# K turned by VectorE in blocks and put in order through DRAM, in a fused gated cross-attention kernel

**Trace summary.** How to read it: one execution, slowest core, us unless ns; L and a number is a source line. 1 busy time by engine, 2 the same in 40 slices (tenths; PEclk the granted TensorE clock), 3 DMA queues, 4 the chain that set the end, 5 groups by cost and what they waited for, 6 DMA issues and landing times.

```text
span 1636.6 us, 32348 instructions
## 1 busy us (share of the span) xinstructions
PE 1575.1 (96%) x9420; PEld 1391.4 (85%) x9420; DVE 1195.8 (73%) x2355; ACT 901.1 (55%) x3415; POOL 660.9 (40%) x613
## 2 busy tenths in 40 slices
PE   5899999999999999999999999999999987799998
PEld 5888888888888888888888888888888875688886
DVE  5576676767878787877778777787877775597765
ACT  3554656555555555555555565556565554455443
POOL 4353544444444444544545454444444443300000
PEclk8999999999999999999999999999999998999999
DMA  4455555555565555556555555566555554411111
GB/s 163 146 176 165 175 172 168 172 174 174 174 197 170 173 171 171 173 165 193 190 175 166 179 167 174 165 192 194 165 189 166 165 167 152 142 41 45 45 45 30
DMA packets 260167, 254.56 MB, mean 156 GB/s; under 512 B 30944, under 2 KB 178656, under 8 KB 260064
## 3 DMA queue, kind: packets, MB, share of 16 engines
q1 hardware_dynamic: 240624, 219.12, 44.2%
q10 hardware_dynamic: 19440, 34.15, 5.6%
HBM read 177.08 MB, written 76.09 MB: 155 GB/s over the span
## 4 chain that ended last, share of the span: by engine, by line
PE 82%; DVE 7%; DMA 3%; issue 2%; POOL 2%; SPq 2%; ACT 1%; DVEq 0%; POOLq 0%; ACTq 0%
PE ps_kv L1520 8%; PE ps_kv L1521 8%; PE ps_kv L1522 8%; PE ps_q L1520 7%; PE ps_q L1522 7%; PE ps_q L1521 7%; PE ps_y L1520 7%; PE ps_y L1521 7%; PE ps_y L1522 6%; PE ps_s L1566 6%; PE ps_o L1520 3%; PE ps_o L1521 2%; PE ps_o L1522 2%; PE ps_kv L1540 1%; PE ps_tq L1527 1%
## 5 line engine op out<-in xcount | busy, mean ns | idle before, releaser
L668 POOL TENSOR_TENSOR w_lo<-raw,w_hi 128x512 fp32r<-128x512 f32 x316 | 406.9, 1293 | 246.4 <-ACT w_hi L749 246.2
L1520 PE MATMUL ps_kv<-w_hi,kvt_hi 128*128 128x256 f32 x1032 | 300.6, 291 | 9.2 <-DVE work L1015 9.2
L663 POOL TENSOR_TENSOR ssq<-ssq,half 128x4 f32<-128x4 f32 x128 | 140.7, 1099 | 399.7 <-DVE ssq L989 399.7
L1521 PE MATMUL ps_kv<-w_lo,kvt_hi 128*128 128x256 f32 x1032 | 295.1, 286 | 0.0
L1522 PE MATMUL ps_kv<-w_hi,kvt_lo 128*128 128x256 f32 x1032 | 294.9, 286 | 0.0
L770 ACT ACTIVATE parts<-ps_o 128x512 fp32r<-128x512 f32 x128 | 76.5, 598 | 339.2 <-PE ps_o L1522 331.9
L794 ACT ACTIVATE ps_tp<-ps_s,nmax 128x128 f32<-128x128 f32 x512 | 173.7, 339 | 89.5 <-DVE nmax L1034 89.5
L1520 PE MATMUL ps_y<-w_hi,parts 128*128 128x512 f32 x512 | 207.9, 406 | 10.2 <-DVE parts L1010 5.8
L1520 PEld LDWEIGHTS ps_kv<-w_hi,kvt_hi 128*128 128x128 f32 x1032 | 200.0, 194 | 13.1 <-DVE work L1015 10.2
L1520 PE MATMUL ps_q<-w_hi,kvt_hi 128*128 128x512 f32 x504 | 209.6, 416 | 1.3 <-DVE kvt_lo L985 0.7
L1521 PE MATMUL ps_y<-w_lo,parts 128*128 128x512 f32 x512 | 204.7, 400 | 0.0
(11 more groups left out here) (339 smaller groups left out, 3455.0 us busy)
## 6 DMA issues: line engine op xcount, KB each, us to landing
raw<-in_L_xattn_Wq SPq DMA_DIRECT2D x128, 256.0 KB, 3.1
q_scratch<-work ACTq DMA_DIRECT2D x128, 256.0 KB, 2.4
work<-q_scratch SPq DMA_DIRECT2D x512, 64.0 KB, 2.1
raw<-in_L_xattn_Wo SPq DMA_DIRECT2D x128, 256.0 KB, 3.1
p_scratch<-work SPq DMA_DIRECT2D x128, 256.0 KB, 2.0
work<-p_scratch SPq DMA_DIRECT2D x512, 64.0 KB, 2.2
raw<-in_L_xattn_Wk SPq DMA_DIRECT2D x30, 256.0 KB, 3.1
raw<-in_L_xattn_Wv SPq DMA_DIRECT2D x30, 256.0 KB, 2.9
```

The costliest lines, as they stand in the source:

```text
L663: pow_ = lambda out, a, n: nc.gpsimd.tensor_tensor(out, a, half[:, 0:n], ALU.pow)
L668: nc.gpsimd.tensor_tensor(piece_home(w_lo, it, j), raw_piece(it, j), as_fp32(piece_home(w_hi, it, j)), ALU.subtract).then_inc(w_lo_set, 1)
L1520: mm(out, a_hi_, b_hi_, start=k == 0, stop=False)
L1521: mm(out, a_hi_, b_lo_, start=False, stop=False)
```

**Old kernel.**

| | before |
|---|---|
| median of 3 runs | 1633.59 us (1632.84 to 1634.32) |
| profiled execution: its own time, its span | 1638.42 us, 1636.6 us |
| TensorE (PE) busy | 1575.1 us, 96% |
| VectorE (DVE) busy | 1195.8 us, 73% |
| ScalarE (ACT) busy | 901.1 us, 55% |
| GpSimd (POOL) busy | 660.9 us, 40% |
| mean granted TensorE clock | 0.983 |
| DMA queue q1 (SyncE's) and q10 (ScalarE's) | 44.2% and 5.6% of 16 engines' span |
| store of Q's or P's blocks, issue to landing | 2.4 and 2.0 us |
| one of four loads of them, issue to landing | 2.1 and 2.2 us |
| share of TensorE in the chain that ended last | 82% |

**Task.**

```python
kv = jnp.concatenate([context, latents], axis=1)          # (32, 128, 512)
q = rms_norm((latents @ Wq).reshape(...), q_norm_w)       # 32 heads of 128
k = rms_norm((kv @ Wk).reshape(...), k_norm_w)            # 8 KV heads of 128
v = (kv @ Wv).reshape(...)
scores = jnp.einsum('bhgqd,bhkd->bhgqk', qg, k) / sqrt(128)
out = softmax(scores) @ v
x = x + tanh(g_xattn) * (out @ Wo)
x = x + tanh(g_ffn) * moe(layernorm(x))
```

**Change tried.** The four transposes of K on TensorE are left out except for the first four K tiles. In place of them VectorE scales K inside its PSUM bank, turns it in 32 x 32 blocks into the SBUF tile that held the scaled K, SyncE writes that tile to DRAM and reads it back in order into K^T with four transfers, and VectorE multiplies K^T by its weight in place. The scale stands in the next unit, in front of the scale of P, where it stood at the end of its own unit; the weight is applied at the end of units 0 to 3. ScalarE, which uses the same SBUF tile for its squares, now waits for the store of the tile before. K^T is laid out with its 128 rows split in four runs of 32, 128 elements apart, in one tile.

```diff
-        kT = kT_all.rearrange("p (c b h k) -> p c b h k", c=CELLS, h=2, b=NB)
+        kT = kT_all.rearrange("p (c i b h k) -> p c i b h k", c=CELLS, i=4, h=2, b=NB)
+        k_blocks = khat_all
...
+            def put_k(turned, cell):
+                sp.wait_ge(k_blk, turned)
+                sp.dma_start(k_dram[cell], k_blocks).then_inc(k_out, 16)
+
+            def get_k(turned, cell):
+                sp.wait_ge(k_out, turned * 16)
+                for j in range(4):
+                    src = k_dram[cell].rearrange("(i k) (j x) -> j k i x", i=4, j=4)
+                    sp.dma_start(kT_all[j * 32:(j + 1) * 32, cell * 512:(cell + 1) * 512].rearrange("k (i x) -> k i x", i=4),
+                                 src[j]).then_inc(k_in, 16)
...
+                if read:
+                    get_k(*read)
                 for where, j in coming[:1]:
                     load_piece(where, j)
...
                     put_p(turned, s % 2)
+                    if written:
+                        put_k(*written)
                     get_p(turned, s % 2)
...
             def k_part(n, bank):
                 act_e.wait_ge(k_done, n + 1)
+                if not isinstance(n, int) or n > CELLS:
+                    act_e.wait_ge(k_out, n * 16 - CELLS * 16)
...
-            def k_turned(n, c, bank):
-                dve.wait_ge(tk_done, n + 1)
-                V.tensor_scalar(kT[:, c, :, :, :].rearrange("p b h k -> p (b h k)"), bank, kw, None, ALU.mult).then_inc(kT_set, 1)
+            def weigh_k(turned, c):
+                dve.wait_ge(k_in, turned * 64)
+                t = kT_all[:, c * 512:(c + 1) * 512]
+                V.tensor_scalar(t, t, kw, None, ALU.mult).then_inc(kT_set, 1)
...
-                V.tensor_tensor(khat[:, :, :, :], by_pair(bank),
+                V.tensor_tensor(khat[:, :, :, :] if isinstance(n, int) and n < CELLS else by_pair(bank), by_pair(bank),
...
+            def turn_kb(n, bank):
+                dve.wait_ge(k_set, n + 1)
+                turn_blocks(bank, k_blocks).then_inc(k_blk, 1)
...
-                    if taken and not (start and s <= CELLS):
-                        k_turned(*taken)
...
                     if since(it, s, 4):
                         o_low(i - 4)
+                    if k_before(it, s):
+                        scale_k(*k_before(it, s))
+                        turn_kb(*k_before(it, s))
...
                     if s < CELLS:
                         v_low(it, s)
-                    if new:
+                    if k_weighted(it, s):
+                        weigh_k(*k_weighted(it, s))
+                    if start and s < CELLS:
                         scale_k(new[0], new[2])
...
-                    last = mm(ps_s[:, r * HD:(r + 1) * HD], qT[:, r * P:(r + 1) * P], kT[:, c, r // 2, hh, :], start=True, stop=True)
+                    last = mm(ps_s[:, r * HD:(r + 1) * HD], qT[:, r * P:(r + 1) * P], kT[:, c, :, r // 2, hh, :], start=True, stop=True)
...
-                    if k_turn(it, s):
-                        turn_k(*k_turn(it, s))
+                    if first_turn(it, s) is not None:
+                        turn_k(first_turn(it, s))
```

More of the change, by code:

```diff
@@ L40, with flamingo_block @@
     ROWS += _n
-def flamingo_block(nc, x, ctx_rows, g_xattn, g_ffn, wq, wk, wv, wo, qnw, knw, gate_w, gate_b, w1, b1, w2, b2, consts, x2_dram, p_dram, q_dram, out):
+def flamingo_block(nc, x, ctx_rows, g_xattn, g_ffn, wq, wk, wv, wo, qnw, knw, gate_w, gate_b, w1, b1, w2, b2, consts, x2_dram, p_dram, q_dram, k_dram, out):
     fp32, f32r, i32 = mybir.dt.float32, mybir.dt.float32r, mybir.dt.int32
@@ L224, in flamingo_block @@
             "q_squared", "q_eps", "q_rsqrt", "qhat_set", "q_blocks_turned", "q_out", "qT_in"))
-        k_sq, k_eps, k_pow, k_set = (sem(n) for n in ("k_squared", "k_eps", "k_rsqrt", "khat_set"))
+        k_sq, k_eps, k_pow, k_set, k_blk, k_out, k_in = (sem(n) for n in ("k_squared", "k_eps", "k_rsqrt", "khat_set", "k_blocks_turned", "k_out", "kT_in"))
         vhi_set, vlo_set, kT_set = (sem(n) for n in ("v_hi_set", "v_lo_set", "kT_set"))
@@ L269, in k_ahead, with first_turn, k_before, k_written @@
             return s - CELLS if s >= CELLS and not is_last(it) else None
-        def k_turn(it, s):
-            if isinstance(it, int) and it == 0 and 1 <= s <= CELLS:
-                return s - 1, s - 1, k_bank(True, s - 1)
+        def first_turn(it, s):
+            return s - 1 if isinstance(it, int) and it == 0 and 1 <= s <= CELLS else None
+        def k_before(it, s):
             if s > CELLS and not is_last(it):
-                return it * CELLS + (s - 1), s - 5, k_bank(False, s - 5)
+                return it * CELLS + (s - 1), k_bank(False, s - 5)
             if s == 0 and not (isinstance(it, int) and it == 0):
-                return it * CELLS + 3, 3, k_bank(False, 3)
+                return it * CELLS + 3, k_bank(False, 3)
             return None
-        def k_taken(it, s):
-            if isinstance(it, int) and it == 0 and 1 <= s <= CELLS:
-                return k_turn(it, s)
+        def k_written(it, s):
+            if s > CELLS and not is_last(it):
+                return it * CELLS + (s - CELLS), s - 5
+            if s == 0 and not (isinstance(it, int) and it == 0):
+                return it * CELLS, 3
+            return None
+        def k_read(it, s):
             if s > CELLS + 1 and not is_last(it):
-                return it * CELLS + (s - 2), s - 6, k_bank(False, s - 6)
+                return it * CELLS + (s - 5), s - 6
             if s < 2 and not (isinstance(it, int) and it == 0):
-                return it * CELLS + 2 + s, 2 + s, k_bank(False, 2 + s)
+                return it * CELLS + (s - 1), 2 + s
+            return None
+        def k_weighted(it, s):
+            if s < CELLS and not (isinstance(it, int) and it == 0):
+                return it * CELLS + (s - 3), s
             return None
@@ L518, in get_q, with counted @@
                     sp.dma_start(qT[j * 32:(j + 1) * 32, :].rearrange("k (i x) -> k i x", i=4), src[j]).then_inc(q_in, 16)
+            def put_k(turned, cell):
[7 more added lines that the diff above has]
+                                 src[j]).then_inc(k_in, 16)
+            def counted(of):
+                return of if of is None or isinstance(of[0], int) else (sp.snap(of[0]), of[1])
             def unit_loads(it, s):
+                written, read = counted(k_written(it, s)), counted(k_read(it, s))
                 if since(it, s, 1):
@@ L1011, in o_low, with first_turned @@
                                 as_fp32(oT_hi[:, :, :, :]), ALU.subtract).then_inc(oTlo_set, 1)
-            def k_turned(n, c, bank):
-                dve.wait_ge(tk_done, n + 1)
-                V.tensor_scalar(kT[:, c, :, :, :].rearrange("p b h k -> p (b h k)"), bank, kw, None, ALU.mult).then_inc(kT_set, 1)
+            def first_turned(c):
+                dve.wait_ge(tk_done, c + 1)
+                V.tensor_scalar(kT_all[:, c * 512:(c + 1) * 512].rearrange("p (i x k) -> p x i k", i=4, x=2 * NB),
+                                k_bank(True, c).rearrange("p (x i k) -> p x i k", x=2 * NB, i=4), kw, None, ALU.mult).then_inc(kT_set, 1)
+            def weigh_k(turned, c):
+                dve.wait_ge(k_in, turned * 64)
+                t = kT_all[:, c * 512:(c + 1) * 512]
+                V.tensor_scalar(t, t, kw, None, ALU.mult).then_inc(kT_set, 1)
             def k_sum(n):
@@ L1288, in iteration @@
                     i = it * UNITS + s
-                    new, taken = k_new(it, s), k_taken(it, s)
+                    new = k_new(it, s)
                     if since(it, s, 2):
                         row_max(i - 2)
-                    if taken and not (start and s <= CELLS):
-                        k_turned(*taken)
                     if since(it, s, 5):
@@ L1314, in iteration @@
                         turn_p(i - 2)
-                    if taken and start and s <= CELLS:
-                        k_turned(*taken)
+                    if first_turn(it, s) is not None:
+                        first_turned(first_turn(it, s))
                     sum_q(i)
@@ L1535, in project_q, with turn_k @@
                                           for c in range(CH)], each).then_inc(q_done, 1)
-            def turn_k(n, c, bank):
-                pe.wait_ge(k_set, n + 1)
+            def turn_k(c):
+                pe.wait_ge(k_set, c + 1)
+                bank = k_bank(True, c)
                 for k in range(2 * NB):
@@ L1626, in iteration @@
                     if is_last(it) and s == 5:
-                        pe.wait_ge(kT_set, it * CELLS + CELLS)
+                        pe.wait_ge(k_blk, it * CELLS)
                     elif is_last(it) and s > 5:
@@ L1654, in iteration @@
                             pe.wait_ge(vlo_set, it * CELLS + CELLS)
+                        elif start and s == 5:
+                            pe.wait_ge(kT_set, CELLS)
                         else:
```

(5 more changed lines are left out.)

**Effect.** Slower: a run takes 1.5% more time than it did.

The kernel with the change took 1658.52 us (median of 4 runs, 1655.32 to 1665.69) against 1633.95 us before: the ratio is 1.0153, 95% interval 1.0117 to 1.0189. It is slower by about 25 us; 1609 us had been forecast.

A forecast was written before the change was run, and what follows sets the result against it. The prediction took TensorE, busy 96% of the span, to set the time: 1633.6 - 26 us of transposes gave 1607.4 us, plus 1.5 us for short waits in layer-norm units, so 1609 us, range 1604 to 1619.

The forecast's parts named there:

- TensorE sets the time, and each K tile gives back 0.44 us, 26 us in all.: TensorE's queue, 96% busy: four transposes leave for 60 of 64 K tiles; Q-to-K step 0.78 to 0.34 us.
- VectorE can pay, nothing piles up there, and K's own trip is hidden.: VectorE gains at most 0.72 us per K tile, 43 us, against 131.6 us idle; K has over two units to return.
- ScalarE's squares wait some 1.5 us for the store of K's blocks, which a 55% busy engine can bear.: ScalarE's squares of K come some 1.5 us later in the unit, waiting for K's store; ScalarE is busy 55%.
- P's and Q's trips through DRAM end well before TensorE asks for them, and 31 MB more should not hurt queues busy at 44%.: P's and Q's scales are delayed by about 0.69 us more VectorE work; early-ending trips and 44% busy queues absorb it.
- The strongest way to the other side was Q's turn 0.6 us late in each of 60 units, 1643 us.: Later P and squares delay Q's turned blocks: 36 us waits against 26 us saved; slower had chance 0.04.

**Why the prediction was wrong.**

The main cause: K's trip through DRAM puts five more issues per K tile into SyncE's in-order queue, which with them has no spare time left in a unit of 10 us, and the store of K, queued there behind P's store, holds up ScalarE. The saving on TensorE was real and was given back about twice over: the kernel took 1658.5 us against 1634.0 before. In three terms, from ratios to the kernel before, which took 1635.1 us beside the next two runs: leaving the transposes out with nothing in their place gave 1612.8 us, 22 us less than before. ScalarE's wait for the store of K is worth 20 us: with the squares written to a free buffer, and VectorE waiting for the store in ScalarE's place, the kernel took 1640.2 us instead of 1658.5. The other 27 us, from 1612.8 to 1640.2, come with the trip itself and the one more pass on VectorE that goes with it. Of the 25 us lost in all some 7, by an estimate, came through TensorE's granted clock, which stood at 0.50 for 3 to 6 us around its longer waits: its distance from 1, summed from 60 to 1300 us, is 11.9 us in the profiled execution after and 5.1 us before.

Point by point:

- *TensorE sets the time, and each K tile gives back 0.44 us, 26 us in all.* The mechanism was right and the size nearly so: 0.34 us where 0.78 stood, and 22 us measured alone. The sum behind it had a slip: 1633.6 - 26 is 1607.6 and not 1607.4 us, which changes nothing.
- *VectorE can pay, nothing piles up there, and K's own trip is hidden.* Right in the main. The block transpose took 717 ns, the weight's pass 546 ns where 741 had been allowed. With K's scale and turn taken away from in front of P's scale the kernel took 1643.7 us against 1640.2 with them there: the order on VectorE does not matter. TensorE's listed waits hold none for K's blocks or K^T behind the first iteration. What the extra pass itself costs was not measured alone.
- *ScalarE's squares wait some 1.5 us for the store of K's blocks, which a 55% busy engine can bear.* This step failed. The wait was 145.4 us over 45 times, 3.2 us each and up to 6.1, because the store is issued behind P's store and landed in 2.7 us. And the busy share of ScalarE said nothing, since VectorE waits in order for the sum of those squares (77.1 us, 22.2 before) with the gate's work and the row maximum behind it. The row maximum, the softmax, P's scale and the turn of Q all slid. TensorE waited 17 times for Q's turn behind unit 7 and unit 0, but only 6.2 us in all; its largest wait became the one for the low part of P, 15.5 us over 7 times where it had been 5.8.
- *P's and Q's trips through DRAM end well before TensorE asks for them, and 31 MB more should not hurt queues busy at 44%.* This is the step that failed most. The 44% is the share of time in which the DMA engines move packets; the issuing queue is another resource, and it was not priced. Before, SyncE spent in each unit about 1.75 us on issuing Q's four loads, 1.76 us on P's four, 2.0 us from the issue of P's store to its landing, and 0.4 us on each of two or three weight pieces, some 6.6 us together, with P's blocks ready only 4.3 to 6.0 us into the unit. K adds 1.9 us for its four loads and 0.4 us for its store, which goes out while P's is under way. And P's store, now behind other transfers, took 3.4 us in unit 1: 6.6 + 1.9 + 1.4 = 9.9 us of a unit of 10.0. After, the median issue of Q's loads in units 0, 1 and 2 came 3.2, 3.6 and 3.9 us into the unit, where it was 0.3, 1.1 and 0.6 us.
- *The strongest way to the other side was Q's turn 0.6 us late in each of 60 units, 1643 us.* It named one of the two ways, through the later squares, but saw it only behind VectorE's order and not in SyncE's queue.

That transfers in this queue cost so much without any work of the engines is shown by putting K's transfers, unused, into SyncE's queue of the kernel without transposes: it went from 1612.8 to 1681.2 us. With the same number of transfers but 1 MB in all instead of 31 it still took 1659.9 us. So most of that price is in the issues, and the rest in the bytes. These unused transfers go from DRAM to DRAM and took 3.0 us of issue per K tile against 2.3 us in the change, so their price is more than the real kernel pays, and how the 27 us divide between the queue and VectorE's extra pass is not shown. With K's transfers moved to ScalarE's queue, units 2 and 3 fell by 5 us each over 14 iterations, but the units 0 together rose by 16 us, with TensorE waiting for P's low part, and the kernel took 1654.8 us. With K's store put ahead of P's it took 1671.6 us, with all of K's transfers behind P's loads 1690.2 us: neither order made room.

The Trainium skill, page "DMA: Bandwidth & Descriptors", section "Issuing engines are not separate DMA queues", says that spreading transfers over engines saves only the time of the issuing sequencer, which it calls usually small beside the transfer. In this kernel that time was not small, and the measurement decides: the issue of four 64 KB loads held the queue for 1.75 us, a landing took 2.1 us, and issues with nearly no bytes cost 47 us of the kernel's time.

One thing is open: in the profiled execution after the change ScalarE once stood 4.6 us in the middle of a softmax, put down to "issue", and TensorE lost 4.4 us by it; whether that belongs to the change is not known. The granted clock stood at 0.50 from 1140 to 1146 us around the end of that wait, so it weighs more than its 4.4 us.

**What to carry to other kernels.**

Before a transfer is added to an in-order issuing queue, add up that queue's own unit: every issue by its length in the timeline, and every wait for a landing that stands in it, at the length it has behind other transfers (here 3.4 instead of 2.0 us), against the length of the unit. The share of the DMA engines and the bytes do not tell it; the queue's waits do, since an engine that still waits for its inputs in 94 of 128 units has room, and one that does so in 18 has none. And where a buffer is shared between a store in flight and an engine's scratch output, the engine inherits the store's place in the queue, so give the scratch output a buffer of its own first.

**What the runs showed of the hardware.**

A store's time to land depends on what was issued just ahead of it in the same queue. P's 256 KB store, alone behind a wait, came back in 2.0 to 2.2 us in every unit of the kernel without transposes; issued straight behind Q's four loads and a weight piece it took 3.3 to 3.7 us, also where the whole run moved only 1 MB more. With K's transfers on ScalarE's queue, the same bytes as in the kernel after, it was back at 2.0 to 2.5 us in seven of eight units. So lateness feeds itself: a queue that has lost its gap also gets longer round trips, and it stayed late in units 2 to 4, where nothing of K is issued.

The issue of a small transfer was no shorter than that of a large one: four loads of 2 KB, DRAM to DRAM, took 2.46 us of the queue, about as much as the same four with 64 KB each (2.48 us in the median), four of 64 KB from DRAM to SBUF 1.75 us, or 1.9 us in the mean of K's.

The scores read K in four runs of 32 elements, 128 apart, without a price: eight score matmuls took 1.05 us before and after.

TensorE's granted clock was 0.50, its 1.2 GHz level, around single waits in the kernel after: for about 3 us behind one of 2.0 us, and for 6 us around the end of one of 4.4 us. Eight score matmuls took 1.91 us in that second stretch where they took 1.05 us otherwise.
